# The first step's weight casts reordered, and the last token group scaled in two halves

### What is the reference?

```python
def cell(h, x):                                  # 32 steps, x: 128 x 256
    gi, gh = x @ W_ih + b_ih, h @ W_hh + b_hh    # each split in r, z, n
    r, z = sigmoid(i_r + h_r), sigmoid(i_z + h_z)
    n = tanh(i_n + r * h_n)
    return (1.0 - z) * n + z * h
hs = scan(cell, cond, x)
gate, up = split(hs @ ternary(w_gate_up).T)      # H = 1024 each
h = silu(gate) * up
hn = h * rsqrt(mean(h * h) + eps)
out = x + hn @ ternary(w_proj).T                 # 128 x 32 x 256
```

### Which lines change?

In step 0 ScalarE's order becomes: high part of W_ih's r, of the start state, of W_hh's r, both n parts, the sigmoid of r, and only then the two z parts. GpSimd makes the low part of W_hh's z instead of W_ih's z, and no longer that of the start state, which VectorE makes, as it does W_ih's z. In the last group VectorE makes tile 5's low part after tile 6's hidden values, and GpSimd adds squares 5 and 6 before it makes tile 6's low part. The high products of tile 6 (H6) go ahead of the token sums; these are made by pairs of steps (T0 and Ta, T2 and Tb) in two banks, with a mean and a scale for each pair; the other products of tiles 6 and 7 follow by pairs (L0, L2).

```diff
@@ -31,7 +31,7 @@
 PE_ALONE = ["G0", "C6", "U0", "G1", "U1", "C7", "G2", "U2", "S", "G3", "U3", "G4", "D0", "D1", "U4", "D2", "G5",
             "U5", "D3", "G6", "U6", "D4", "G7", "U7", "D5"]
 PE_END = ["G0", "C6", "U0", "G1", "U1", "C7", "G2", "U2", "S", "G3", "U3", "G4", "D0", "D1", "U4", "D2", "G5",
-          "U5", "D3", "G6", "U6", "D4", "Ga", "Ua", "Gb", "Ub", "D5", "Ta", "T6", "Tb", "E0", "E2"]
+          "U5", "D3", "G6", "U6", "D4", "Ga", "Ua", "Gb", "Ub", "D5", "H6", "T0", "T2", "Ta", "Tb", "L0", "L2"]
 
 
 def f32(ap):
@@ -153,7 +153,7 @@
         x_lo_early, c_lo = sem("x_lo_early"), sem("c_lo")
         rz_seed, n_seed = sem("rz_seed"), sem("n_seed")
         h_left, hT_left, h_hi_left, h_lo_left = (sem(n) for n in ("h_left", "hT_left", "h_hi_left", "h_lo_left"))
-        wi_z_ok = sem("wi_z_ok")
+        wh_z_ok = sem("wh_z_ok")
         r_hn_ok, n_pre_ok, zh_ok, zm_n_ok, h_ok, h_lo, x_lo = (
             sem(n) for n in ("r_hn_ok", "n_pre_ok", "zh_ok", "zm_n_ok", "h_ok", "h_lo", "x_lo"))
 
@@ -212,6 +212,8 @@
             cols = slice(0, 2 * P) if half == "a" else slice(2 * P, 4 * P)
             banks = (gate_bank(NG - 1, HT - 1), up_bank(NG - 1, HT - 1)) if half == "a" else (ps_n[:], ps_rz[:])
             return cols, banks[0][:, cols], banks[1][:, cols], HT * NG + (half == "b")
+
+        last_sq = (ps_sq[:, 0:2], up_bank(NG - 1, HT - 2)[:, 0:2])
 
         def state(parts, t):
             return parts[:, :, t % SR, :]
@@ -316,11 +318,9 @@
                                         ALU.subtract).then_inc(x_lo_early, 1)
 
             input_lo(0)
-            pool.wait_ge(h_hi, 1)
-            nc.gpsimd.tensor_tensor(state(st_lo, -1), cT[:], f32(state(st_hi, -1)), ALU.subtract).then_inc(c_lo, 1)
-            pool.wait_ge(wi_hi_ok, 3)
-            nc.gpsimd.tensor_tensor(wi_lo[:, :, GATES[2]], wi[:, :, GATES[2]], f32(wi_hi[:, :, GATES[2]]),
-                                    ALU.subtract).then_inc(wi_z_ok, 1)
+            pool.wait_ge(wh_hi_ok, 3)
+            nc.gpsimd.tensor_tensor(wh_lo[:, :, GATES[2]], wh[:, :, GATES[2]], f32(wh_hi[:, :, GATES[2]]),
+                                    ALU.subtract).then_inc(wh_z_ok, 1)
 
             def quantised(u):
                 pool.wait_ge(q_mag_ok, u + 1)
@@ -367,8 +367,12 @@
                     add_square(G, j)
                     low_part(G, j)
                     return
+                if n == NG * HT - 3:
+                    add_square(G, j)
+                    return
                 if n == NG * HT - 2:
                     add_square(G, j)
+                    pool.wait_ge(hid_lo_ok, n)
                     low_part(G, j)
                     return
                 low_part(G, j)
@@ -391,7 +395,10 @@
                     tile(G, j)
                     if alone and j == 0:
                         finish(G - 1)
-            finish(NG - 1)
+            for half in range(2):
+                pool.wait_ge(ms_ok, NG + half)
+                cols = slice(2 * half, 2 * half + 2)
+                nc.gpsimd.tensor_tensor(inv[:, cols], ms[:, cols], minus_half[:, cols], ALU.pow).then_inc(inv_ok, 1)
 
 
         @block.scalar
@@ -533,12 +540,15 @@
             nc.scalar.activation(table[:], ones[:], ACT.Sigmoid)
             act.wait_ge(ld_x0, 16)
             input_hi(0)
+            w_ih_hi(0)
             act.wait_ge(ld_cT, 16)
             nc.scalar.copy(state(st_hi, -1), cT[:]).then_inc(h_hi, 1)
-            for i in range(3):
-                w_ih_hi(i)
-                w_hh_hi(i)
+            w_hh_hi(0)
+            w_ih_hi(1)
+            w_hh_hi(1)
             r_gate(0)
+            w_ih_hi(2)
+            w_hh_hi(2)
             act.wait_ge(ld_x1, 16)
             input_hi(1)
 
@@ -742,6 +752,11 @@
                 nc.vector.tensor_scalar(ms[:], ps_sq, 1.0 / H, EPS, ALU.mult,
                                         ALU.add).then_inc(ms_ok, 1)
 
+            def last_mean(half):
+                dve.wait_ge(sq_tok, NG + half)
+                nc.vector.tensor_scalar(ms[:, 2 * half:2 * half + 2], last_sq[half], 1.0 / H, EPS, ALU.mult,
+                                        ALU.add).then_inc(ms_ok, 1)
+
             def rows_out(G):
                 dve.wait_ge(down, G + 1)
                 dve.wait_ge(inv_ok, G + 1)
@@ -751,6 +766,7 @@
                 for s in range(GS):
                     if G == NG - 1 and s == 2:
                         dve.wait_ge(down, NG + 1)
+                        dve.wait_ge(inv_ok, NG + 1)
                     last = nc.vector.scalar_tensor_tensor(
                         out=o_st[:, s, :], in0=ps_out[:, s, :], scalar=inv[:, s:s + 1],
                         in1=x_ring[:, (GS * G + s) % XR, :], op0=ALU.mult, op1=ALU.add)
@@ -853,10 +869,13 @@
                 nc.vector.tensor_tensor(wh_lo[:, :, cols], wh[:, :, cols], f32(wh_hi[:, :, cols]),
                                         ALU.subtract).then_inc(wh_ok, 1)
 
-            for i in range(2):
-                w_ih_lo(i)
-                w_hh_lo(i)
-            w_hh_lo(2)
+            w_ih_lo(0)
+            dve.wait_ge(h_hi, 1)
+            nc.vector.tensor_tensor(state(st_lo, -1), cT[:], f32(state(st_hi, -1)), ALU.subtract).then_inc(c_lo, 1)
+            w_hh_lo(0)
+            w_ih_lo(1)
+            w_hh_lo(1)
+            w_ih_lo(2)
             reset(0)
             candidate(0)
             first_new_state()
@@ -976,13 +995,18 @@
                     gated(G, j)
                     hidden(G, j)
 
+            dve.wait_ge(hid_hi_ok, HT * NG - 2)
+            dve.wait_ge(hid_lo_ok, HT * NG - 3)
+            nc.vector.tensor_tensor(hid_lo[:, 5 % RING], hid[:, 1], f32(hid_hi[:, 5 % RING]),
+                                    ALU.subtract).then_inc(hid_lo_ok, 1)
             last_gated("a")
             last_hidden("a")
             last_gated("b")
             last_hidden("b")
             last_lo("a")
+            last_mean(0)
             last_lo("b")
-            mean_square(NG - 1)
+            last_mean(1)
             rows_out(NG - 1)
 
 
@@ -1179,30 +1203,35 @@
                                    start=False, stop=part is hid_lo and j == HT - 1, skip_group_check=True)
                 return mm
 
-            def last_down(s):
+            def last_high():
+
+                for first in (0, 2):
+                    down_part(hid_hi, hid_hi_ok, HT - 2, (first, first + 1))
+
+            def last_rows(s):
 
                 steps = (s, s + 1)
-                for j in (6, 7):
-                    down_part(hid_hi, hid_hi_ok, j, steps)
-                    mm = down_part(hid_lo, hid_lo_ok, j, steps)
-                mm.then_inc(down, 1)
+                down_part(hid_hi, hid_hi_ok, HT - 1, steps)
+                down_part(hid_lo, hid_lo_ok, HT - 2, steps)
+                down_part(hid_lo, hid_lo_ok, HT - 1, steps).then_inc(down, 1)
 
             def last_squares(part):
 
-                if part == "a":
+
+                steps = (0, 1) if part in ("0", "a") else (2, 3)
+                first = part in ("0", "2")
+                if part == "0":
                     pe.wait_ge(ms_ok, NG - 1)
-                    pe.wait_ge(sq_last, 1)
-                elif part == "b":
-                    pe.wait_ge(sq_last, 2)
+                    pe.wait_ge(sq_added, 7 * NG - 1)
+                elif part == "2":
+                    pe.wait_ge(hid_ok, HT * NG - 1)
                 else:
-                    pe.wait_ge(sq_added, 7 * NG - 1)
-                squares = sq_sum[:] if part == "6" else hid_sq[:, 1]
-                for s in {"a": (0, 1), "b": (2, 3)}.get(part, range(GS)):
-                    mm = pe.matmul(ps_sq[:, s:s + 1], squares[:, s * P:(s + 1) * P], ones[:],
-                                   start=(s == 0 and part == "a"),
-                                   stop=part == "b" or (part == "6" and s < 2),
-                                   skip_group_check=True)
-                if part == "b":
+                    pe.wait_ge(sq_last, 1 if part == "a" else 2)
+                squares = sq_sum[:] if first else hid_sq[:, 1]
+                for s in steps:
+                    mm = pe.matmul(last_sq[s // 2][:, s % 2:s % 2 + 1], squares[:, s * P:(s + 1) * P], ones[:],
+                                   start=first and s % 2 == 0, stop=not first, skip_group_check=True)
+                if not first:
                     mm.then_inc(sq_tok, 1)
 
             def q_group_sums(u, halves=(0, 1)):
@@ -1218,8 +1247,10 @@
                 kind, which = item[0], item[1:]
                 if kind == "T":
                     last_squares(which)
-                elif kind == "E":
-                    last_down(int(which))
+                elif kind == "H":
+                    last_high()
+                elif kind == "L":
+                    last_rows(int(which))
                 elif which in ("a", "b"):
                     last_product(which, "gate" if kind == "G" else "up")
                 elif kind == "G":
@@ -1249,10 +1280,7 @@
```

(10 more changed lines are left out.)

### Where does the old version spend its time?

How to read it: one execution, slowest core, us unless ns; L and a number is a source line. 1 busy time by engine, 2 the same in 40 slices (tenths; PEclk the granted TensorE clock), 3 DMA queues, 4 the chain that set the end, 5 groups by cost and what they waited for, 6 DMA issues and landing times.

```text
span 346.1 us, 5621 instructions
## 1 busy us (share of the span) xinstructions
PE 340.6 (98%) x2054; PEld 296.0 (86%) x2059; DVE 233.1 (67%) x459; ACT 223.1 (64%) x438; POOL 186.2 (54%) x157
## 2 busy tenths in 40 slices
PE   8999999999999999999999999999999999999996
PEld 3989988788988889888888889888898888898895
DVE  7578788899576556754668554875657545765755
ACT  5768888886756757555766666567575556566660
POOL 3315571465825436255454437354462555798793
PEclk9999999999999999999999999999999999999996
DMA  7894000044001000130001000010001000010101
GB/s 239 303 403 210 3 0 2 0 165 202 1 2 62 2 0 0 62 122 2 0 0 62 0 2 1 3 61 0 2 0 50 12 1 2 0 63 1 61 2 61
DMA packets 7891, 18.72 MB, mean 54 GB/s; under 512 B 564, under 2 KB 4788, under 8 KB 7352
## 3 DMA queue, kind: packets, MB, share of 16 engines
q1 hardware_dynamic: 7176, 17.97, 13.7%
q10 hardware_dynamic: 688, 0.39, 0.4%
HBM read 14.17 MB, written 4.19 MB: 53 GB/s over the span
## 4 chain that ended last, share of the span: by engine, by line
PE 87%; POOL 3%; issue 2%; DVE 2%; DMA 2%; ACT 2%; SPq 1%; DVEq 0%; POOLq 0%
PE ps_ffn L1081 28%; PE ps_out L1119 15%; PE ps_rz L993 7%; PE ps_rz L998 7%; PE ps_rz L994 6%; PE ps_n L993 3%; PE ps_n L998 3%; PE ps_n L994 3%; POOL sq_sum L361 2%; DMA work<-in_L_cond_W_hh_dram 2%; PE ps_rz L1081 2%; PE ps_t L1074 1%; PE ps_ffn L993 1%; PE ps_ffn L994 1%; PE ps_ffn L998 1%
## 5 line engine op out<-in xcount | busy, mean ns | idle before, releaser
L354 POOL TENSOR_TENSOR hid_lo<-work,hid_hi 128x512 fp32r<-128x512 f32 x63 | 83.2, 1320 | 103.5 <-ACT hid_hi L445 99.5
L1081 PE MATMUL ps_ffn<-st_hi,wguT 128*128 128x512 f32 x236 | 93.6, 397 | 0.2 <-DVE work L727 0.2
L1081 PE MATMUL ps_ffn<-st_lo,wguT 128*128 128x512 f32 x236 | 92.6, 392 | 0.0
L361 POOL TENSOR_TENSOR sq_sum<-sq_sum,work 128x512 f32<-128x512 f32 x55 | 73.2, 1331 | 1.1
L727 DVE TENSOR_TENSOR work<-work,ps_ffn 128x512 f32<-128x512 f32 x55 | 37.6, 683 | 31.5 <-ACT work L441 31.5
L445 ACT CAST hid_hi<-work 128x512 fp32r<-128x512 f32 x63 | 38.7, 615 | 22.9 <-DVE work L737 22.9
L1081 PEld LDWEIGHTS ps_ffn<-st_hi,wguT 128*128 128x128 f32 x236 | 44.4, 188 | 8.3 <-DVE work L727 0.8
L1081 PEld LDWEIGHTS ps_ffn<-st_lo,wguT 128*128 128x128 f32 x236 | 44.4, 188 | 7.4
L737 DVE TENSOR_TENSOR work<-work,ps_ffn 128x512 f32<-128x512 f32 x63 | 43.2, 685 | 4.7 <-PE ps_ffn L1081 2.8
L1119 PEld LDWEIGHTS ps_out<-wpT,hid_hi 128*128 128x128 f32 x240 | 35.7, 189 | 3.7
L1119 PE MATMUL ps_out<-wpT,hid_lo 128*128 128x256 f32 x240 | 38.7, 284 | 0.0
(11 more groups left out here) (218 smaller groups left out, 727.3 us busy)
## 6 DMA issues: line engine op xcount, KB each, us to landing
out_dram<-o_st SPq DMA_DIRECT2D x7, 512.0 KB, 2.6
xT_all<-in_x_dram SPq DMA_DIRECT2D x1, 3072.0 KB, 17.2
x_ring<-in_x_dram SPq DMA_DIRECT2D x1, 3072.0 KB, 11.4
x_ring<-in_L_ffn_w_gate_up_dram SPq DMA_DIRECT2D x4, 512.0 KB, 9.4
x_ring<-in_L_ffn_w_proj_dram SPq DMA_DIRECT2D x2, 512.0 KB, 11.2
x_ring<-in_x_dram SPq DMA_DIRECT2D x1, 1024.0 KB, 5.6
work<-in_L_cond_W_ih_dram SPq DMA_DIRECT2D x3, 256.0 KB, 5.0
work<-in_L_cond_W_hh_dram SPq DMA_DIRECT2D x3, 256.0 KB, 5.2
```

Of the source, the lines that this page charges most:

```text
L354: nc.gpsimd.tensor_tensor(hid_lo[:, j % RING], hid[:, j % 2], f32(hid_hi[:, j % RING]), ALU.subtract).then_inc(hid_lo_ok, 1)
L361: nc.gpsimd.tensor_tensor(sq_sum[:], sq_sum[:], hid_sq[:, j % 2], ALU.add).then_inc(sq_added, 1)
L1081: mm = pe.matmul(bank, w, group_state(part, G, k), start=(k == 0 and i == 0), stop=(k == KD - 1 and i == 1))
```

### How long did it take before?

| | us |
|---|---|
| median of 3 runs | 347.3 |
| profiled execution | 347.93 |
| span in the profile | 346.1 |
| TensorE busy | 340.6 (98%) |
| VectorE busy | 233.1 (67%) |
| ScalarE busy | 223.1 (64%) |
| GpSimd busy | 186.2 (54%) |

### Did it help?

The kernel needs nearly the same time, 0.25% less.

The kernel after took 346.27 us (median of 20 runs, 346.05 to 346.89), the kernel before 347.55 us in the same comparison (20 runs, 346.46 to 348.21). The ratio is 0.9975, 95% interval [0.9966, 0.9983]: 0.25% faster, which is 0.87 us. The two medians lie further apart, 1.28 us, since the times of the kernel before spread over 1.75 us; this text goes by the ratio. The span of the profiled execution went from 346.1 to 344.5 us.

A forecast was written before the change was run, and what follows sets the result against it. The prediction took TensorE to bound the kernel, with the change acting at its two ends. It summed 347.3 + 0.5 (start) - 0.75 (end) to about 347.1 us, range 346.1 to 348.0.

The forecast's parts named there:

- TensorE bounds the run, and what moves at its ends moves the whole: Whole kernel: TensorE has nearly no idle time between its two ends, so what moves there shifts the whole run.
- At the start I expect a loss: Step 0: W_hh's z cast begins at 10.1 instead of 9.71, the state's transposes come 0.4 to 0.7 us later; +0.5.
- At the end I expect a gain: Last group: token sums begin 0.45 sooner, 16 small products instead of 12 (+0.5), 12 large instead of 16 (-0.8); -0.75 in all.
- The second scale comes just as its products end: Last group: the second scale, near 342.1 us, comes just as its pair's products end.
- VectorE's low part near GpSimd is slow: Last group: tile 5's low part on VectorE ends near 336.2, delaying the last tile by 0.3 but not TensorE.

### Why the prediction held the time and missed where it came from

The forecast was 347.1 us, in a range of 346.1 to 348.0, and the kernel took 346.27: inside the range, near its lower end. The main cause of the measured gain of 0.87 us (ratio 0.9975 [0.9966, 0.9983]) is the new end of the last group, and it works in two ways. The first is a chain that is about half a microsecond shorter. The second is that TensorE has no wait left among its small products, so that its clock doesn't fall before the last large ones. With the end alone changed the kernel took 346.50 us, ratio 0.9984 [0.9974, 0.9994], which is 0.55 us; with step 0 alone changed it stood at 1.000 [0.9989, 1.001]. The 0.3 us between 0.55 and 0.87 lie within these intervals.

The two shares are estimates from the executions' mean granted clock. The kernel before had 51 of 85 executions with a fall of the clock (a mean of 0.995 or less), with a median of 347.42 us, and 34 without, with 346.77; all had 347.11. The changed kernel had none in 29, with a median of 346.30. By these numbers the clock is worth 347.11 - 346.77 = 0.34 us, and the shorter chain 346.77 - 346.30 = 0.47. The split isn't firm: in the comparison of the end alone, the same working gives 0.44 for the clock and 0.14 for the chain. That the clock is a cause, not a companion, was shown by adding work: two products that nothing uses, put into the old kernel's gap with nothing else changed, left no execution of 11 with a fall and gave a ratio of 0.9989 [0.9981, 0.9998]. The same two products in the kernel with only tile 5's low part moved took it from a ratio of 1.002 to 1.0001.

Point by point:

**TensorE bounds the run, and what moves at its ends moves the whole.** This held: it is busy for 98 and 99% of the span, and the first transpose of the state and GpSimd's sum for tile 4 in the last group came earlier by similar amounts (0.19 and 0.28 us) in the profile after.

**"At the start I expect a loss", +0.5 us.** This step failed. It had the last cast of W_hh's z pushed back by the sigmoid and by the late casts, from 9.71 to 10.1. ScalarE had room: r's sum was ready at 8.5, the sigmoid ran from 8.58 to 8.97 in a gap, and the cast began at 9.37, right behind the other z cast. Over all profiles that cast began between 8.90 and 9.71 with the old order, where three of the five traces name its load as what it waited for, and between 9.14 and 9.88 with the new one. Behind it the described queue is real but small. GpSimd's subtraction and then step 1's input low part delay TensorE, and the first transpose comes 4.70 to 4.72 us after the cast in five profiles (4.92 in a sixth), against 4.55 to 4.57 in four with the old order (4.67 in a fifth). That is a loss of some 0.15 us, not 0.5. The times leave it open: with step 0 alone changed the ratio was 1.000 [0.9989, 1.001], and with the new end in both the kernel took 346.50 us with the old step 0 and 346.27 and 346.35 with the new one, no loss at all; but among executions without a fall of the clock, step 0 alone took 347.05 us (8 of them) against 346.64 for the kernel before (15), 0.4 more.

**"At the end I expect a gain", -0.75 us.** The direction and the mechanism held for the sum of squares: without tile 5's low part the last one waited only for ScalarE's square (it began at 336.19) and ended at 337.49, near the 337.75 of the forecast. TensorE, with tile 6's high products ahead, began the token sums at 337.64 after no wait. The sum behind it was mis-sized, as it priced the four large products that move ahead mostly at half clock (3.15 us for 16, so 0.8) and left the clock out as a thing that changes. At full clock sixteen take about 1.9 us (a pair every 0.24 us where the gaps were filled), so four are worth 0.47, and the four small ones that now stand behind GpSimd's sum too cost 0.26 (16 took 1.76, 12 took 1.50): by the order alone it is 0.2, not 0.3. The rest was the wait, the second scale and the clock. The end stretch, from the start of GpSimd's sum for tile 4 to the issue of the last store, fell in the profile by 1.60 us, from 10.87 to 9.27. Of this 1.00 is the clock, as the old end with its gap filled and its clock held measured 9.87.

**The second scale comes just as its products end.** It came earlier, near 340.9, and held nothing up. But that there are two scales counts, which the forecast didn't price. With the clock held, the old kernel's first output rows waited for the single scale at 340.93, while its products went on. With one scale put back into the changed kernel, the end stretch was 9.79 instead of 9.27 us and the time 347.35 us.

**VectorE's low part near GpSimd is slow.** Tile 5's took 1.55 us, and ended at 336.12, as forecast (336.2). It delayed tile 7, and this was hidden because tile 6's high products and the sums of the tiles before stood ahead of tile 7's square. With this part of the change alone TensorE waited 0.49 us for tile 7's square, the clock fell in 10 of 12 executions, and the kernel took 348.03 us, slower than before (1.002).

So the parts of the end don't add up. The low part alone is a loss; each of three parts taken back from the whole (the low part, the place of tile 6's high products, the second scale) left an end stretch of 9.76 to 9.85 us, hardly below the old end at full clock (9.87), and a ratio of 1.0001 to 1.0012. Each time another thing ended last: with GpSimd making tile 5's low part, its sum of squares, 0.43 us after TensorE was ready; with tile 6's high products behind the token sums or with one scale, the scale for the first output rows. The forecast summed terms, and landed 0.2 below before where 0.87 was measured: a start 0.5 too dear, and an end whose -0.75 is near the 0.81 of the medians by chance, as half-clock prices stood in for the clock's share.

Three things stay open: why the kernel with one scale was 1.0 us behind the whole change in time and only 0.52 in the trace, though its clock never fell; why the kernel with tile 5's low part back on GpSimd was 0.9 us behind even in its executions without a fall, with 0.58 in the trace; and how much step 0's order costs, between nothing and 0.4 us.

### What carries over to other kernels?

Look at the granted clock of the last slices and at its mean over every execution, not only at one profile. A kernel whose clock falls in half of its executions has a median that hides two times, and a wait of some tenths of a microsecond among small products near the end may be worth closing by putting large products there, which here had to be done anyway. Price each product at the clock that its stretch will have after the change. And where several paths end within half a microsecond of each other, move all of them, or expect little: here the one part of the end tried alone gave a loss, and taking back any of three took the gain.

### What did the runs show of the hardware that was not expected?

After a short wait among one-column products the granted clock fell from full to half in many executions; in the profile before it fell at 340.4, and the last wait had ended at 338.4. With 0.23 us of waits between 336 and 340 us of the profile it fell in 51 of 85 executions of the kernel before and in 3 of 11 with step 0 alone changed, with 0.49 in 10 of 12, and with none in 0 of 52 (three kernels: the whole change, its end alone, and one scale); with 0.09, 0.12, 0.31 and 0.43 it was 0 of 11, 4 of 12, 6 of 12 and 5 of 12. The order isn't strict, so the length of the wait isn't all that counts. The same kernel behaves differently from one execution to the next: the page "TensorE: Matmul & The Clock Gate" of the Trainium skill, section "What's actually happening", reports this for the first matmuls of a kernel. What varied here were the last ones, full clock in 34 of 85 executions of the kernel before and half clock in the other 51.

VectorE's subtraction of two SBUF operands of 128x512 took 0.67 us alone and 1.55 beside GpSimd, while the sum of GpSimd that it overlapped took 1.29 us, no longer than the others (1.30): only the one that started later lost time.
